# Two graph layers in one kernel: one program per engine, and a last stage with resident masks, deferred totals and x1 added by DMA

### What is the reference?

```python
h = jnp.maximum(_layernorm(x), 0.0)
HQ, HK = h @ W_Q, h @ W_K
attn = softmax((HQ @ HK.T) * adj / sqrt(512), axis=1)
x = x + attn @ (h @ W_V)

h = jnp.maximum(_layernorm(x), 0.0)
mask = (adj > 0).astype(x.dtype)
for i in range(8):
    feats = h @ kernels[i]
    diff = (feats @ attn_self[i])[:, None] - (feats @ attn_neigh[i])[None, :]
    dense = exp(-(diff * diff)) * mask
    dense = dense / (dense.sum(axis=1, keepdims=True) + EPS)
    outs.append(dense @ feats + biases[i])
x = x + relu(concatenate(outs, axis=-1))
```

### Which lines change?

Each engine now runs one program through all five functions. Where a block ended, each engine adds one to a counted semaphore, and begins the next function by waiting until it is five. In the last stage:

- the four mask tiles of a chunk stay in SBUF for both parts of the chunk, and are loaded once per chunk, where two slots were reloaded for each part;
- the masking is one VectorE instruction for each pair of heads, pair 1 first, and the product with `feats` and the DMA add wait for their own pair;
- the DMA adds take heads 2 and 3 of all 32 steps, VectorE's adds head 1 of all odd steps, so that TensorE sums no extra heads in the last four steps;
- the partial totals are read by TensorE after step 2 of the next part (`flush`), with two sets of `partial`, and the sums of a new part start there;
- x1 is added to `y` in SBUF by an accumulating DMA, after `rectify`, and the store follows it;
- `w` has 7 slots where it had 8, and the turning back comes every 5 steps where it came every 6.

```diff
-MASK_SLOTS = 2
+MASK_SLOTS = 4
@@ every function, every engine (here attend, scalar)
+            act.wait_ge(res["projected"], ENGINES)
...
+            act.sem_inc(res["attended"], 1)
-        block = stack.enter_context(nc.Block())
@@ aggregate
-    WS = 8
+    WS = 7
-    TURN_AT, TURN_EVERY = 4, 6
+    TURN_AT, TURN_EVERY = 4, 5
-    DMA_ENDS = BLOCKS - 4
-    DVE_ENDS = BLOCKS - 2
+    FLUSH_AT = 2
-        partial = sb("partial", [P, CHAINS, 2, MC])
+        partial = sb("partial", [P, 2, CHAINS, 2, MC])
-        x1 = sb("x1", [P, MT, GH * F])
@@ on_tensor, sums_of_part
-            return [a for a in range(GH) if not (k < DMA_ENDS and a in DMA_HEADS)
-                    and not (k < DVE_ENDS and k % 2 and a == DVE_HEAD)]
+            return [a for a in range(GH) if a not in DMA_HEADS and not (k % 2 and a == DVE_HEAD)]
-                while len(waiting) >= 2:
+                while k > FLUSH_AT and len(waiting) >= 2 and len(turns[k]) < 2:
-            waiting += [(BLOCKS, DVE_HEAD)]
-            waiting += [(BLOCKS + 1 + i, a) for i in range(CHAINS) for a in DMA_HEADS]
@@ sync
-            for i in range(MASK_SLOTS, STEPS // MASK_BLOCKS):
-                chunk, _, k = at(MASK_BLOCKS * i)
-                sp.wait_ge(masked, MASK_BLOCKS * (i - MASK_SLOTS + 1))
+            for chunk in range(1, N // MC):
+                for i in range(MASK_SLOTS):
+                    used = (GROUPS * chunk - 1) * BLOCKS + (i + 1) * MASK_BLOCKS
+                    sp.wait_ge(masked, PAIRS * used)
@@ gpsimd
-                pool.wait_ge(masked, g + 1)
+                pool.wait_ge(masked, PAIRS * g + 1)
                 if k < CHAINS:
-                    if q:
-                        pool.wait_ge(w_used, BLOCKS * q)
+                    if q >= 2:
+                        pool.wait_ge(flushed, q - 1)
+            def add_x1(q):
+                chunk, group, _ = at(q * BLOCKS)
+                pool.wait_ge(y_ready, q + 1)
+                pool.dma_start(y[:, :, :], x1_view[chunk, group], accum_op=ALU.add).then_inc(x1_added, 16)
+            def store(q):
+                pool.wait_ge(x1_added, 16 * (q + 1))
+                pool.dma_start(y_view[chunk, group], y[:, :, :]).then_inc(y_stored, 16)
             for q in range(PARTS):
+                for k in range(BLOCKS):
                     add(q * BLOCKS + k)
+                    if q and k == ADD_AT + 2:
+                        add_x1(q - 1)
+                    if q and k == ADD_AT + 5:
+                        store(q - 1)
@@ scalar
-                act.wait_ge(w_used, BLOCKS * (q + 1))
+            def copy_sums(q):
+                act.wait_ge(flushed, q + 1)
                 act.activation(sumsT[:, :], psR[:, 0:HALF], ACT.Copy).then_inc(outT_copied, 1)
+                if behind == FLUSH_AT and q >= 1:
+                    copy_sums(q - 1)
@@ vector
-                dve.scalar_tensor_tensor(out=w[:, slot, :, :],
+                for pair in reversed(range(PAIRS)):
+                    heads = slice(2 * pair, 2 * pair + 2)
+                    dve.scalar_tensor_tensor(out=w[:, slot, heads, :],
-                if k % 2 == 0 and 4 <= k <= DVE_ENDS:
+                if k % 2 == 0 and g and k != 2:
                     add(g - 1)
-                dve.scalar_tensor_tensor(out=y[:, :, :], in0=y[:, :, :], scalar=0.0, in1=x1[:, :, :],
-                                         op0=ALU.max, op1=ALU.add).then_inc(y_ready, 1)
+                dve.tensor_scalar(y[:, :, :], y[:, :, :], 0.0, None, ALU.max).then_inc(y_ready, 1)
@@ tensor
-                pe.wait_ge(masked, g + 1)
-                for pair in range(PAIRS):
+                for pair in reversed(range(PAIRS)):
+                    pe.wait_ge(masked, PAIRS * (g + 1) - pair)
+            def flush(q):
+                last = q * BLOCKS + BLOCKS - 1
+                for chain in range(CHAINS):
+                    pe.wait_ge(dma_added[q % 2][chain], dma_adds(last, chain))
+                    for u, a in enumerate(DMA_HEADS):
+                        half_sums(u, a, partial[:, q % 2, chain, a - DMA_HEADS[0], :], stop=(chain == CHAINS - 1 and u == 1))
+                pe.wait_ge(dve_added, dve_adds(last))
+                half_sums(0, DVE_HEAD, dve_partial[:, :], stop=True).then_inc(flushed, 1)
                 gather(g)
+                if q >= 0 and k == FLUSH_AT:
+                    flush(q)
+            flush(PARTS - 1)
```

More of the change, by code:

```diff
@@ L31 @@
 P = 128
+ENGINES = 5
 N, D = 4096, 512
@@ L120, in _, with project_rows @@
             pool.wait_ge(done, 1)
-def project_rows(nc, ident, x, wqT, wkT, wvT, res):
+def project_rows(nc, block, ident, x, wqT, wkT, wvT, res):
     AHEAD = 2
@@ L192, in _ @@
                 turn_h(b)
+            sp.sem_inc(res["projected"], 1)
         @block.gpsimd
@@ L241, in _ @@
                 pool.wait_ge(hT_loaded[i], 32 * BLOCKS // 2)
+            pool.sem_inc(res["projected"], 1)
         @block.scalar
@@ L295, in _ @@
                     root((s + EARLY) // SPAN)
+            act.sem_inc(res["projected"], 1)
         @block.vector
@@ L444, in _ @@
             dve.wait_ge(val_low, BLOCKS)
+            dve.sem_inc(res["projected"], 1)
         @block.tensor
@@ L486, in _, with attend @@
                     project(psY, s - LAG, m_parts, y_ready)
-def attend(nc, ident, res):
+            pe.sem_inc(res["projected"], 1)
+def attend(nc, block, ident, res):
     TURN = 1024
@@ L541, in _ @@
         def _(sp):
+            sp.wait_ge(res["projected"], ENGINES)
             def step(at):
@@ L564, in _ @@
             pipeline(sp, step, 1)
+            sp.sem_inc(res["attended"], 1)
         @block.gpsimd
         def _(pool):
+            pool.wait_ge(res["projected"], ENGINES)
             def load_strip(b, q):
@@ L607, in _ @@
                 pool.wait_ge(s, 16 * STRIPS // 2 * BLOCKS)
+            pool.sem_inc(res["attended"], 1)
         @block.tensor
         def _(pe):
+            pe.wait_ge(res["projected"], ENGINES)
             def score(b, c):
@@ L641, in _ @@
             pipeline(pe, step, 1)
+            pe.sem_inc(res["attended"], 1)
         @block.scalar
         def _(act):
+            act.wait_ge(res["projected"], ENGINES)
             def step(at):
@@ L658, in _ @@
             pipeline(act, step, 0)
+            act.sem_inc(res["attended"], 1)
         @block.vector
         def _(dve):
+            dve.wait_ge(res["projected"], ENGINES)
             def step(at):
@@ L718, in _, with graph_rows @@
             dve.wait_ge(stat_step, 3 * BLOCKS)
-def graph_rows(nc, ident, st, terms, res):
+            dve.sem_inc(res["attended"], 1)
+def graph_rows(nc, block, ident, st, terms, res):
     XS = 4
@@ L751, in _ @@
         def _(sp):
+            sp.wait_ge(res["attended"], ENGINES)
             for b in range(BLOCKS):
@@ L760, in _ @@
                         sp.dma_start(asn[:, i, :], res[name].partition_broadcast(P)).then_inc(a_loaded, 16)
+            sp.sem_inc(res["featured"], 1)
         @block.scalar
         def _(act):
+            act.wait_ge(res["attended"], ENGINES)
             def normalize(b):
@@ L792, in _ @@
                 copy_feats(b)
+            act.sem_inc(res["featured"], 1)
         @block.vector
         def _(dve):
+            dve.wait_ge(res["attended"], ENGINES)
             dve.tensor_scalar(var[:, :], moments[:, :, 1], LN_EPS, None, ALU.add).then_inc(var_ready, 1)
@@ L826, in _ @@
             dve.wait_ge(t_ready, BLOCKS)
+            dve.sem_inc(res["featured"], 1)
         @block.tensor
         def _(pe):
+            pe.wait_ge(res["attended"], ENGINES)
             def turn(b):
@@ L849, in _ @@
                 mm.then_inc(y_ready, 1)
+            pe.sem_inc(res["featured"], 1)
         @block.gpsimd
         def _(pool):
+            pool.wait_ge(res["attended"], ENGINES)
             pool.wait_ge(norm_step, 6)
@@ L865, in _, with distance_terms @@
             pool.wait_ge(filled, 1 + len(NEAR_ONES) + len(FAR_ONES))
-def distance_terms(nc, ident, st, terms, res):
+            pool.sem_inc(res["featured"], 1)
+def distance_terms(nc, block, ident, st, terms, res):
     S, T = 0, 1
@@ L932, in _ @@
         def _(pool):
+            pool.wait_ge(res["featured"], ENGINES)
             pool.memset(ones[:, :], 1.0).then_inc(ones_ready, 1)
+            pool.sem_inc(res["termed"], 1)
         @block.sync
         def _(sp):
+            sp.wait_ge(res["featured"], ENGINES)
             for i in range(MASK_SLOTS):
@@ L940, in _ @@
                              ).then_inc(res["mask_loaded"][i], 16)
+            sp.sem_inc(res["termed"], 1)
         @block.vector
         def _(dve):
+            dve.wait_ge(res["featured"], ENGINES)
             dve.tensor_copy(ident_half[:, :], ident[:, :]).then_inc(piece, 1)
@@ L1004, in _ @@
                 keep(dve.tensor_copy, dve, i, kept[0])
+            dve.wait_ge(kept[0], 2 * ROUNDS)
+            dve.sem_inc(res["termed"], 1)
         @block.scalar
         def _(act):
+            act.wait_ge(res["featured"], ENGINES)
```

(126 more changed lines are left out.)

31 lines of the change are left out of this document (15 added, 16 removed).

### Where does the old version spend its time?

The page is one execution under the profiler, slowest core; times in us unless marked ns, Lnnn a source line. Parts: engine busy times, 40 slices in busy tenths (PEclk is TensorE's granted clock), DMA queues, the critical chain, the costliest instruction groups (busy, mean ns, idle before and its releaser), DMA issues. The chain is left out here.

```text
span 3248.4 us, 47514 instructions
## 1 busy us (share of the span) xinstructions
PE 3104.3 (96%) x17964; PEld 1180.8 (36%) x17964; DVE 2016.3 (62%) x2341; ACT 1425.8 (44%) x979; POOL 1093.1 (34%) x1110
## 2 busy tenths in 40 slices
PE   6978999999999999999897999999999999999998
PEld 2433444444444444444343222222222222222222
DVE  5743333333333333333256899999999999999997
ACT  2321111111111111111245767676766677676665
POOL 3423444444444444444342222222222222222222
PEclk8988999999999999999898999999999999999999
DMA  8757777778777777776322899988888999888887
GB/s 183 194 135 164 183 184 187 184 184 187 182 183 182 184 186 181 181 184 165 105 68 75 191 190 204 199 192 194 191 194 192 199 196 201 194 193 193 192 194 151
DMA packets 485704, 578.66 MB, mean 178 GB/s; under 512 B 362352, under 2 KB 362352, under 8 KB 485552
## 3 DMA queue, kind: packets, MB, share of 16 engines
q0 software_dynamic: 106576, 377.81, 52.3%
q1 hardware_dynamic: 378976, 198.77, 26.0%
HBM read 214.70 MB, written 41.94 MB: 79 GB/s over the span
## 5 line engine op out<-in xcount | busy, mean ns | idle before, releaser
L1218 DVE SCALAR_TENSOR_TENSOR w_w<-mask_tile,w_w 128x2048 f32<-128x2048 int8 x512 | 1157.8, 2285 | 61.9 <-ACT w_w L1192 61.8
L1192 ACT ACTIVATE w_w<-w_psD,neg_unit 128x2048 f32<-128x2048 f32 x512 | 1007.4, 1968 | 416.8 <-PE w_psD L1300 353.9
L1314 PE MATMUL w_psO<-w_w,feats 128*64 128x512 f32 x4096 | 993.7, 606 | 0.0
L617 PE MATMUL a_psS<-hT_hi,a_gT 128*128 128x512 f16 x2048 | 619.8, 381 | 37.6 <-DMA a_gT<-g_dram 21.4
L1161 POOL DMA_DIRECT2D w_partial<-w_w x400 | 342.3, 856 | 812.6 <-DVE w_w L1218 599.8
L650 ACT ACTIVATE a_scores<-a_scores,a_neg_max 128x4096 f32<-128x4096 f32 x32 | 118.7, 3709 | 842.1 <-DVE a_neg_max L686 842.1
L680 DVE CUSTOM_DVE_ANT_0 a_scores<-a_psS,a_adj,a_row_scale 128x512 f32<-128x512 f32 x256 | 192.2, 751 | 403.0 <-PE a_psS L617 333.6
L581 POOL TENSOR_SCALAR a_flags<-a_strip 128x1024 int8<-128x1024 f32 x128 | 355.7, 2779 | 184.4 <-DMA a_strip<-adjT 181.6
L1314 PEld LDWEIGHTS w_psO<-w_w,feats 128*64 128x64 f32 x4096 | 248.6, 136 | 397.1 <-issue 381.7
L617 PE MATMUL a_psS<-hT_lo,a_gT 128*128 128x512 f16 x1024 | 390.1, 381 | 0.0
L628 PE MATMUL a_psU<-v_hi,a_pT_hi 128*128 128x512 f16 x1024 | 388.4, 379 | 0.0
(11 more groups left out here) (181 smaller groups left out, 2106.3 us busy)
## 6 DMA issues: line engine op xcount, KB each, us to landing
w_partial<-w_w POOLq DMA_DIRECT2D x448, 512.0 KB, 6.9
a_strip<-adjT POOLq DMA_DIRECT2D x128, 512.0 KB, 5.4
a_adj<-adj SPq DMA_DIRECT2D x128, 512.0 KB, 4.8
mask_tile<-mask_dram SPq DMA_DIRECT2D x64, 512.0 KB, 5.4
mask_dram<-a_flags POOLq DMA_DIRECT2D x128, 128.0 KB, 3.0
q_xh<-x POOLq DMA_DIRECT2D x32, 256.0 KB, 3.2
g_dram<-q_g_rows POOLq DMA_DIRECT2D x32, 256.0 KB, 4.5
a_x_in<-x POOLq DMA_DIRECT2D x32, 256.0 KB, 3.9
```

The lines of the kernel that those rows point to most:

```text
L617: mm = pe.matmul(psS[c % 2][:, :], gT[:, b.parity, g, t * P:(t + 1) * P], res[hT][:, t, c * TPC:(c + 1) * TPC, :], start=(i == 0), stop=(i ...
L1192: act.activation(w[:, slot, :, :], psD[:, :].rearrange("p (a m) -> p a m", a=GH), ACT.Exp, scale=res["neg_unit"][:, :]).then_inc(exped, 1)
L1218: dve.scalar_tensor_tensor(out=w[:, slot, :, :], in0=mask_tile[:, i % MASK_SLOTS, g % MASK_BLOCKS, :].unsqueeze(1).broadcast_to([P, GH, MC ...
L1314: mm = pe.matmul(psO[pair][F * i:F * i + F, :], feats[:, k, F * head:F * head + F], w[:, slot, 2 * pair + i, :], start=(k == 0), stop=(k = ...
```

### What were the times without the change?

| what | value |
|---|---|
| device time, median of three | 3250.97 us |
| profiled execution's own time | 3250.01 us |
| its span | 3248.4 us |
| PE busy over the span | 3104.3 us (96%) |
| DVE busy over the span | 2016.3 us (62%) |
| ACT busy over the span | 1425.8 us (44%) |
| last stage, 2400 to 3000 us: PE, DVE, ACT busy of 600 us | 586.66, 549.71, 419.18 us |
| the same stretch: granted clock, DMA share | 1.00, 0.90 |
| 2060 to 2070 us, inside a part: DMA share | 1.06 |
| 2036 to 2050 us, start of a part: DMA share | 0.65 |
| out store and x1 load of a part, issue to landing | 3.6 and 5.4 us |

### What was expected?

The prediction took TensorE to bound the last stage, with VectorE and the DMA engines nearly level after the change. Its terms summed as 3,251 - 33 - 3 + 12 + 5 = 3,232 us, range 3,203 to 3,262 us.

### Faster or slower?

The kernel now needs 0.56% less time.

After the change the kernel takes 3233.20 us (median of four runs, 3230.29 to 3234.99), where before takes 3251.36 us in the runs compared with it (3248.36 to 3252.58): a ratio of 0.9944, 95% interval 0.993 to 0.9959, so 18 us less. The profiled execution of after has a span of 3233.4 us and is the slowest of its four runs, so the two profiles differ by only 15.0 us.

A forecast was written before the change was run, and what follows sets the result against it.

The forecast's parts named there:

- Fewer sums: Last four steps of each part: TensorE drops nine head blocks' sums, 36 instructions, 2.05 us a part, 33 us over 16.
- Stalls: Last stage: TensorE, VectorE and DMA engines need nearly the same time, with seven slots instead of eight; 12 us given back.
- Moving the rest of the burst removes nothing.: Moving the rest of each part's end burst behind the next part's third step gains nothing, as TensorE does not idle there.
- Stage ends: Four stage ends without a block change were to give perhaps 3 us.
- The tail: A DMA accumulate before the last store adds 5 us, estimated from the x1 load's 5.4 us landing less VectorE's 1.2.
- The cost of masking in two halves: Last stage, VectorE: two mask instructions cost up to 0.15 us more a step, 4.8 us a part.
- The strongest way to the other side: Three chains of accumulating DMAs slow down and hold the seven slots; a part takes 93 us, 3,270 us; slower: 0.16.

### Why the total came out as forecast, and which of its terms did not

The forecast was 3,232 us and the time 3,233.2 us, but that the two are so close is partly luck: the terms missed in both directions, and the misses cancelled. The main cause of the gain is that TensorE, which bounds the last stage, takes 36 fewer recorded sum instructions (nine head blocks of four) in each of 16 parts: a part went from 91.93 to 90.34 us, and the 512 steps from 1474.5 to 1450.5 us. With eight of the nine head blocks given back to TensorE the steps took 1472.9 us again. In the two profiles, whose spans differ by 15.0 us where the medians differ by 18, this gain of 24.0 us stands beside 5.5 us ahead of the last stage, and against them stand 14.5 us in the tail, from the last product to the end. The forecast had 21, 3 and 5 us in these three places.

- **Fewer sums, forecast 33 us.** The step was right and its price nearly so: at 57 ns a record (48 took 2.73 us before) 36 records are 2.05 us a part, and TensorE's busy time fell by 1.91 us. The part shortened by 1.59 us because TensorE's idle time rose from 2.03 to 2.35 us.
- **Stalls, forecast 12 us given back, from VectorE and the DMA engines near their limits.** Of 33 us 24 came through, so 9 us were lost, but not for the reason given: about 2 us are the sums' price, about 5 us TensorE's longer idle time, and the rest lies in parts a little longer than the one measured (90.47 us on the mean of thirteen). With half the bytes in the adding DMAs (share 0.63 in place of 1.03) the part still took 90.34 us, and ScalarE's 101 us of waits on the adds vanished with no effect. The DMA engines' own time came out at about 92 us a part (share 1.02 of 90.34 us), above the 90 that was forecast, and cost nothing even so. With the mask in one instruction VectorE was busy less and the 512 steps took 4.3 us more. That seven slots for the exponentials cost nothing where there were eight was not tested by itself. What TensorE waits for is the exponential, which frees the single buffer of squared distances: 20.3 us between 2036 and 2956 us before, 24.4 us after, which is nearly all of its idle time. These are waits of 0.3 us each, seven in a part before and eight after, so about one more step of a part now ends in such a wait. Waits of TensorE, same stretch, before and after:

```profile
PE w_psD L1300 <- ACT w_w L1192: 20.3, 70, 0.3
```

```profile
PE w_psD L1346 <- ACT w_w L1229: 24.4, 81, 0.6
```

- **"Moving the rest of the burst removes nothing."** The forecast said this of reading the partial totals later, and that it only frees the start of the partial sums. It is true of the burst's own time, and wrong as a judgement of the move. With the sums taken off TensorE but the totals still read in the part's last step the kernel took 3389.8 us, 137 us more than before, as TensorE waited up to 8.3 us in each part for the last adds to land. With the totals read three steps into the next part, TensorE's waits for the adds were 0.4 us in all between 1900 and 3200 us. Reading them later is what lets the removal pay.
- **Stage ends, forecast 3 us.** Mis-sized. With them alone changed the kernel took 3242.6 us against 3252.7, by the ratio 6 to 12 us less. Nearly all of it is at the first stage end, between the first two functions, where the gap from the last store to the next function's first load fell from 10.8 to 2.4 us. With the whole change the gap is the same 2.4 us, but only 5.5 us show ahead of the last stage, as the first function happened to end 2.2 us later than before in that profile. What fills the longer gap no row names, and so it stays open; the other three ends changed the later start times by less than 1 us.
- **The tail, forecast 5 us.** Mis-sized: 14.5 us. The accumulate of x1 is the part that was seen, though its own working, 5.4 us less 1.2, gives 4.2 us and not 5. Its issue to the store's issue is 5.96 us, and with the last part's x1 loaded early the tail was 5.9 us shorter. The part that was missed is that the last adds of the last part now stand before its totals. With the adds ending four steps earlier, and the accumulate of x1 left as it is, the tail was 8.1 us shorter; 5.9 and 8.1 us together are 14.0 of the 14.5. Before, the totals followed the last product at once:

```profile
3228.00 1.94 PE L1314 MATMUL w_psO<-w_w,feats 128*64 128x512 f32 x8
...
3231.18 1.48 PE L1333 MATMUL w_psR<-w_partial,w_pick 128*32 128x256 f32 x24
3233.17 0.44 PE L1344 MATMUL w_psN<-ident,w_outT 128*128 128x128 f32 x2 [0.51 <-ACT w_sumsT L1202]
```

After, from the timeline of TensorE and then of GpSimd's queue:

```profile
3204.84 0.64 PE L1375 MATMUL w_psR<-w_partial,w_pick 128*32 128x256 f32 x8 [3.90 <-DMA w_partial<-w_w]
3207.30 1.94 PE L1375 MATMUL w_psR<-w_partial,w_pick 128*32 128x256 f32 x16 [1.82 <-DMA w_partial<-w_w]
...
3210.55 0.69 PE L1395 MATMUL w_psN<-ident,w_outT 128*128 128x128 f32 x2 [0.48 <-ACT w_sumsT L1241]
```

```profile
3220.11 1.29 POOL L1198 DMA_DIRECT2D w_y<-x_dram  x1 [20.21 <-DVE w_y L1310]
3226.07 0.80 POOL L1204 DMA_DIRECT2D out<-w_y  x1 [4.66 <-DMA w_y<-x_dram]
```

  TensorE waits 3.90 + 1.82 = 5.7 us for two chains. It then works at a granted clock of 0.55 on the mean, between its two levels of 1.2 and 2.4 GHz, from 3204.8 to 3217 us, where the same work before, from 3231.2 to 3239 us, ran at 0.97. From the start of the last product's last instruction to that of the first turning back it is 10.75 us in place of 3.87.
- **The cost of masking in two halves, forecast up to 4.8 us of VectorE's time a part.** The length of one was right (1,215 ns against 1,218), but VectorE's busy time rose by only 2.16 us a part in all, since instructions that follow each other overlap (two in a row took 2.35 us from start to end) and the ReLU without x1 takes 681 ns instead of 1,218. Nor are the halves only a cost: with one instruction for the whole mask, TensorE's waits for the adds between 1900 and 3200 us rose from 0.4 to 3.7 us. The Trainium skill, page "VectorE: DVE Perf Modes", section "The TRN2 errata — SBUF-src ops pay a fixed extra latency per instruction", puts the extra as a fixed cost for each instruction and not as a factor. The trace agrees: 2 x 1,215 less 2,285 leaves 145 ns for the second instruction. The same page of the Trainium skill, section "Mode 2×_2P — use both read ports for one tensor", says that an operation with one source in SBUF can use both read ports for it, in fp32 too. The trace agrees in the ReLU, 681 ns for 1,024 columns where the bias add with two sources takes 1,213.

The strongest way to the other side, three chains of adds that slow down and hold the slots of the exponentials at 93 us a part, did not come: the adds land in 6.9 us at the median, as before, and the parts took 90.34 us.

### What carries over to other kernels?

Taking work off the bounding engine pays only if its replacement is not waited for at once: find the first reader of the last asynchronous add and move that reader later by at least the landing time, and then price the last part by itself, where nothing is left to move behind. In this kernel a wait in the profile was a cost only where the bounding engine's own waits changed with it: 101 us of ScalarE's waits and a DMA share of 1.03 were worth nothing in the parts, while nearly all that TensorE itself waited for was one single buffer. Measure stage ends one by one, from the last store to the next function's first load, and not by an average.

### What did the runs show of the hardware?

- One stage end with a change of block took 10.8 us from the last store to the next load in both profiles that have it, and with a counted semaphore 2.4 us in all six that have it; the three others differed by less than 1 us.
- The mean DMA share held 1.03 over 1,085 us with the median landing of an accumulating 512 KB DMA unchanged at 6.9 us, and with half the bytes a part still took 90.34 us.
- Two waits of TensorE at the end, 3.9 and 1.8 us, came with a granted clock of 0.55 on the mean for 12 us. Over the first 7.8 us of the same work with no such wait it was 0.97 before, and 0.89 with the whole change but the adds ending four steps earlier.
